# Outer products by state index on ScalarE, and the second batch's preparation placed earlier, in a clipped selective scan

### What is the reference?

```python
xr, gate = split(x @ W_in.T); xr = xr + t_emb
xc = silu(causal_depthwise_conv(xr, taps=4) + b_conv)
xn = layernorm(xc) * ln_g + ln_b                      # S = 128, d_inner = 256
Bm, Cm, dt = split(xn @ W_xproj.T, 3)                 # 16 states each
dt = tanh(dt @ W_dt.T + b_dt) * 0.01
Ad = 1.0 + dt * -tanh(A_log)
Bd = Bm * minimum(norm(xn), 1.0)
def step(h, (ad, bd, xt, ct)):                        # h: 16 states x 256 channels
    h = clip(h * ad[:, None] + bd[:, None] * xt[None, :], -10.0, 10.0)
    return h, einsum('n,nc->c', ct, h)
y = scan(step) + D * xn
out = x + (y * silu(gate)) @ W_out.T
```

### What was edited?

Unit by unit, the outer products move: before, VectorE made units 0, 2, 8, 9 and 10, GpSimd 1 and 3 to 7, ScalarE 11 to 15; after, VectorE makes 0 and 8, GpSimd 1 to 4 and 9, ScalarE 5 to 7 and 10 to 15. ScalarE makes one instruction for each of the 16 states of a batch entry, over all of its units of that entry, and these are spread between its copies of `HI`. The preparation of entry 1 begins earlier on VectorE (its statistics before `CT` of entry 0, its `PRJ` and `XN` between the scans of unit 0, its decays after the scans of unit 1), and TensorE has the transposes of entry 1 behind units 2, 3 and 4 where they stood behind 4, 5 and 6. `lower(1)` now comes ahead of `upper(2)`. GpSimd does `inverse_spread(1)` right after its first outer product and makes unit 9 after weighting unit 1.

```diff
--- before.py
+++ after.py
@@ -48,7 +48,7 @@
 XS_GAIN = (2, 1)
 NV = 4
 WARM = (8, 4, 2, 2, 5)
-ACT_UNITS = 11
+ACT_FIRST = (5, 10)
 NBANKS = 4
 
 COLS = [("wqin", D), ("qenc", B), ("bqin", 1), ("bqt", T_ITER), ("bpk", 1), ("bpv", 1), ("bk", 1), ("bq", 1),
@@ -225,16 +225,16 @@
 
         def e_engine(u):
 
-            if u >= ACT_UNITS:
+            if ACT_FIRST[u // UPB] <= u:
                 return "act"
-            return "dve" if u in (0, 2, 8, 9, 10) else "pool"
+            return "dve" if u in (0, UPB) else "pool"
 
         E_ORDER = {k: [u for u in range(UNITS) if e_engine(u) == k] for k in ("act", "pool", "dve")}
 
         def wait_e(eng, u):
             k = e_engine(u)
             if k == "act":
-                eng.wait_ge(s["e_act_ready"], NST)
+                eng.wait_ge(s["e_act_ready"], NST * (u // UPB + 1))
             elif k == "pool":
                 eng.wait_ge(s["e_pool_ready"], E_ORDER[k].index(u) + 1)
             else:
@@ -593,12 +593,12 @@
             turn_convolved(1)
             gate(1)
 
-            side = {0: lambda: rows_of_bc(0), 1: lambda: (weights_everywhere(0), linear_part(0)),
-                    4: lambda: (skip_part(0), add_linear(0), turn_decay(1)), 5: lambda: turn_products(1), 6: lambda: rows_of_bc(1),
-                    7: lambda: (weights_everywhere(1), linear_part(1)), 10: lambda: (skip_part(1), add_linear(1))}
+            side = {0: lambda: rows_of_bc(0), 1: lambda: (weights_everywhere(0), linear_part(0), lower(1)), 2: lambda: turn_decay(1),
+                    3: lambda: turn_products(1), 4: lambda: (skip_part(0), add_linear(0), rows_of_bc(1)),
+                    5: lambda: (weights_everywhere(1), linear_part(1)), 9: lambda: (skip_part(1), add_linear(1))}
             for u in range(UNITS):
                 upper(u)
-                if u >= 2:
+                if u >= 3:
                     lower(u - 1)
                 if u == 0:
                     project(1)
@@ -937,31 +937,29 @@
             input_weights(0)
             running_sums(0)
             next_outer()
+            spread(1)
+            moments(1)
             growth(0)
             output_weights(0)
-            spread(1)
-            moments(1)
-            next_outer()
             centre(1)
             scan(0, 0)
+            projections(1)
             scan(0, 1)
+            normed(1)
+            scan(0, 2)
             causal(0)
-            scan(0, 2)
-            projections(1)
             scan(0, 3)
 
-            between = [lambda: normed(1), lambda: None, lambda: None, lambda: step_times_a(1),
-                       lambda: decay(1), lambda: inverse_decay(1), lambda: None, lambda: products(1),
-                       lambda: first_part(1), lambda: left_over(1), lambda: (second_part(1), input_weights(1)), lambda: (growth(1), all_parts(1)),
-                       lambda: output_weights(1), lambda: None, lambda: None, lambda: running_sums(1)]
+            between = [lambda: step_times_a(1), lambda: decay(1), lambda: inverse_decay(1), lambda: None,
+                       lambda: None, lambda: None, lambda: products(1), lambda: first_part(1),
+                       lambda: left_over(1), lambda: (second_part(1), input_weights(1)), lambda: (growth(1), all_parts(1)), lambda: output_weights(1),
+                       lambda: None, lambda: running_sums(1), lambda: None, lambda: next_outer()]
             side = {8: lambda: (causal(1), gate(0, 0)), UPB + 4: lambda: gate(0, 1)}
             for u in range(1, UNITS):
                 for g in range(GU):
                     scan(u, g)
                     if between:
                         between.pop(0)()
-                if u in (4, 6, 7):
-                    next_outer()
                 if u in side:
                     side[u]()
             v.wait_ge(s["v_ready"], UNITS)
@@ -1088,21 +1086,24 @@
                 act.wait_ge(s["hi_product"], u + 1)
                 a_(HI[:, u, :], bank[u % NBANKS][:], ACT.Copy).then_inc(s["hi_ready"], 1)
 
-            def outer_state(b, n):
-
-                o = E[:, ACT_UNITS:UNITS, :].rearrange("p u (g n c) -> p (u g) n c", n=NST, c=CG)[:, :, n, :]
-                return a_(o, XN[:, b, (ACT_UNITS - b * UPB) * GU * CG:].rearrange("p (g c) -> p g c", c=CG), ACT.Copy, scale=BT[:, b, n:n + 1])
-
-            side = {0: lambda: keep_rows(0), 1: lambda: keep_weights(0), 2: lambda: step_size(1), 3: lambda: squares(1), 6: lambda: keep_rows(1), 7: lambda: keep_weights(1)}
+            def outer_states(b, a, z):
+
+                act.wait_ge(s["bt_ready"], b + 1)
+                act.wait_ge(s["xn_ready"], b + 1)
+                for n in range(a, z):
+                    o = E[:, ACT_FIRST[b]:(b + 1) * UPB, :].rearrange("p u (g n c) -> p (u g) n c", n=NST, c=CG)[:, :, n, :]
+                    a_(o, XN[:, b, (ACT_FIRST[b] - b * UPB) * GU * CG:].rearrange("p (g c) -> p g c", c=CG), ACT.Copy, scale=BT[:, b, n:n + 1]
+                       ).then_inc(s["e_act_ready"], 1)
+
+            outer_states(0, 0, 2)
+            side = {0: lambda: (keep_rows(0), step_size(1), outer_states(0, 2, 4)), 1: lambda: (keep_weights(0), squares(1), outer_states(0, 4, 7)),
+                    2: lambda: outer_states(0, 7, 11), 3: lambda: outer_states(0, 11, NST), 4: lambda: keep_rows(1),
+                    5: lambda: (keep_weights(1), outer_states(1, 0, 4)), 6: lambda: outer_states(1, 4, 8), 7: lambda: outer_states(1, 8, 12),
+                    8: lambda: outer_states(1, 12, NST)}
             for u in range(UNITS):
                 upper(u)
                 if u in side:
                     side[u]()
-                if 6 <= u < 10:
-                    if u == 6:
-                        act.wait_ge(s["bt_ready"], B)
-                    for n in range((u - 6) * NST // 4, (u - 5) * NST // 4):
-                        outer_state(1, n).then_inc(s["e_act_ready"], 1)
 
         @block.gpsimd
         def _(pool):
@@ -1159,14 +1160,20 @@
             pool.wait_ge(s["bt_ready"], 1)
             pool.wait_ge(s["xn_ready"], 1)
             outer(nc.gpsimd, E_ORDER["pool"][0]).then_inc(s["e_pool_ready"], 1)
+            inverse_spread(1)
+            for u in E_ORDER["pool"][1:4]:
+                outer(nc.gpsimd, u).then_inc(s["e_pool_ready"], 1)
             for c in range(OC):
                 reorder(0, c)
+            capped_norm(1)
             skip(0)
-            inverse_spread(1)
-            side = {3: lambda: reorder(1, 0), 4: lambda: reorder(1, 1), 5: lambda: skip(1)}
-            for u in E_ORDER["pool"][1:]:
-                outer(nc.gpsimd, u).then_inc(s["e_pool_ready"], 1)
-            capped_norm(1)
+            side = {3: lambda: reorder(1, 0), 4: lambda: reorder(1, 1), 5: lambda: skip(1),
+                    2: lambda: next_product().then_inc(s["e_pool_ready"], 1)}
+
+            def next_product():
+                pool.wait_ge(s["bt_ready"], B)
+                return outer(nc.gpsimd, UPB + 1)
+
             for u in range(UNITS - 1):
                 if u in side:
                     side[u]()
```

### What does the profiler show before the change?

One profiled execution on the slowest core, in us unless ns is written; L12 is line 12 of the kernel. 1 busy time (PEld: TensorE's weight loads), 2 busy tenths in 40 slices (PEclk: granted clock), 3 DMA queues, 4 the chain that ended last, 5 costly groups with the idle time before them and its releaser, 6 DMA issues.

```text
span 102.6 us, 1887 instructions; the slowest of 8 cores (98.2 to 102.6 us)
## 1 busy us (share of the span) xinstructions
PE 87.7 (85%) x659; PEld 69.2 (67%) x659; DVE 72.6 (71%) x230; ACT 37.9 (37%) x107; POOL 42.0 (41%) x69
## 2 busy tenths in 40 slices
PE   6970529999999899999999989899768969999961
PEld 2540229997888789987787948688546747788730
DVE  5130301468788789887867779969999999659981
ACT  5000201034363443535334393456037778224200
POOL 5000004000009500000000337999999999858930
PEclk9999755579999999999999999999999999999999
DMA  2988999400000000000000000000000000000001
GB/s 65 138 34 204 250 357 279 176 2 0 6 3 0 0 0 3 0 6 0 0 0 0 0 0 6 0 0 3 0 0 0 3 6 0 0 0 6 0 0 51
DMA packets 2305, 4.11 MB, mean 40 GB/s; under 512 B 276, under 2 KB 1444, under 8 KB 2296
## 3 DMA queue, kind: packets, MB, share of 16 engines
q1 hardware_dynamic: 1728, 3.41, 11.3%
q10 hardware_dynamic: 568, 0.58, 5.9%
HBM read 3.86 MB, written 0.13 MB: 39 GB/s over the span
## 4 chain that ended last, share of the span: by engine, by line
PE 55%; DVE 24%; DMA 12%; issue 4%; SPq 1%; ACT 1%; DVEq 0%
PE bank L279 53%; DVE V L913 13%; DMA W<-w 12%; DVE ES L699 2%; SPq L261 1%; PE bank L411 1%; DVE E L248 1%; DVE XN L628 1%; DVE WXG L625 1%; DVE HI L254 1%; DVE inv L831 1%; DVE TRI L625 1%; DVE adec L625 1%; ACT HI L978 1%; DVE p L844 0%
## 5 line engine op out<-in xcount | busy, mean ns | idle before, releaser
L913 DVE TENSOR_TENSOR_SCAN V<-bank,HI 128x128 f32<-128x128 f32 x64 | 22.1, 398 | 2.6 <-PE bank L279 2.5
L254 POOL TENSOR_TENSOR HI<-V,CR 128x256 f32<-128x256 f32 x30 | 21.9, 762 | 2.0 <-DVE V L913 2.0
L279 PE MATMUL bank<-TRI,E 128*128 128x128 f32 x128 | 17.6, 280 | 1.2 <-DVE E L248 1.2
L279 PEld LDWEIGHTS bank<-TRI,E 128*128 128x128 f32 x128 | 15.9, 191 | 3.5 <-issue 1.8
L978 ACT ACTIVATE HI<-bank 128x512 f32<-128x512 f32 x16 | 9.5, 595 | 14.4 <-PE bank L279 14.4
L279 PE MATMUL bank<-Y,BITS 128*128 128x512 bf16 x32 | 9.9, 380 | 0.3 <-ACT HI L978 0.3
L1145 POOL TENSOR_SCALAR root_of<-mv 128x1 f32<-128x1 f32 x2 | 0.5, 254 | 22.5 <-DVE mv L789 22.4
L279 PE MATMUL bank<-XC,W 128*128 128x128 f32 x44 | 9.5, 301 | 0.0
L699 DVE TENSOR_REDUCE ES<-bank 128x64 f32<-128x256 f32 x16 | 6.8, 424 | 2.8 <-PE bank L279 2.5
L279 PE MATMUL bank<-RI,L 68*128 68x256 f32 x32 | 8.7, 394 | 0.0
L279 PE MATMUL bank<-idle 128*128 128x512 bf16 x21 | 7.3, 489 | 1.0 <-DVE idle L630 1.0
(11 more groups left out here) (157 smaller groups left out, 174.5 us busy)
## 6 DMA issues: line engine op xcount, KB each, us to landing
ROWS<-rows SPq DMA_DIRECT2D x1, 912.0 KB, 10.8
W<-w SPq DMA_DIRECT2D x2, 256.0 KB, 7.0
W<-w SPq DMA_DIRECT2D x1, 512.0 KB, 11.3
W<-w SPq DMA_DIRECT2D x1, 384.0 KB, 12.6
W<-w SPq DMA_DIRECT2D x1, 320.0 KB, 10.4
W<-w SPq DMA_DIRECT2D x1, 192.0 KB, 12.5
W<-w SPq DMA_DIRECT2D x1, 160.0 KB, 9.1
RI<-ind ACTq DMA_DIRECT2D x1, 136.0 KB
```

The costliest lines, as they stand in the source:

```text
L254: return e.tensor_tensor(HI[:, u, own].rearrange("p (g t) -> p g t", g=groups), V[:, u % NV, own].rearrange("p (g t) -> p g t", g=groups), ...
L279: return nc.tensor.matmul(o, a, b, start=start, stop=stop, **k)
L913: x = nc.vector.tensor_tensor_scan(V[:, u % NV, gs], bank[u % NBANKS][:, gs], HI[:, u, gs], 0.0, ALU.max, ALU.min)
```

### How fast was the old version?

| what | value |
|---|---|
| time, median of 3 runs (lowest to highest) | 104.38 us (104.15 to 104.52) |
| the profiled execution's own time | 104.41 us |
| its span on the slowest core (core 2); all cores | 102.6 us; 98.2 to 102.6 us |
| busy: TensorE, VectorE, ScalarE, GpSimd | 87.7, 72.6, 37.9, 42.0 us |
| the 64 scans of `V` on VectorE | 22.1 us busy, 2.6 us idle before them |
| chain that ended last: TensorE, VectorE, DMA | 55%, 24%, 12% of the span |
| from 70 to 78 us, busy: TensorE, VectorE, ScalarE, GpSimd | 6.29, 8.00, 2.92, 7.83 us |
| from 86 to 94 us, busy: TensorE, VectorE, ScalarE, GpSimd | 8.00, 5.80, 2.90, 6.03 us |

### What was expected?

VectorE and TensorE were to alternate as the limit, TensorE setting the end after batch 1's output weights. 2.6 us plus 0.5 us, less 0.93, about 0.3 and 0.2 us, gave +1.6 us: 106.0 us, range 104.6 to 107.3 us.

### Did it help?

The kernel now needs 2.7% more time.

The changed kernel took 107.44 us (median of four runs) against 104.27 us before (also four runs, one more than in the table above). The ratio is 1.0269, 95% interval 1.0205 to 1.0333, so it is slower by 2.1 to 3.5 us. The profiled execution took 106.85 us, its slowest core (core 1) spans 105.1 us.

The account below looks back on a forecast made before the run.

Parts of the forecast that it names:

- The direction, by TensorE's order: TensorE, batch 1: three transposes now stand ahead of products the next scan needs; slower by over 0.3%, chance 0.82.
- The sizes of the three waits: VectorE idle about 1.3 us after the inverse decay, 0.9 us after the products, 1.7 us after the output weights.
- When the output weights come: Output weights of batch 1 at about 77.7 us, half a microsecond later than before, though placed one scan earlier.
- TensorE is two units behind from there and sets the end: After the output weights, TensorE begins unit 5 where it began unit 7: 2.6 us more, plus 0.5 us late.
- the waits of 0.93 and 0.30 us for outer products: TensorE's waits for outer products fall away, taking 0.93 us and about 0.3 us off the sum.
- VectorE's slack: At VectorE, 0.2 us of slack, taken off the sum of TensorE's delays.
- The sum, +1.6 us: TensorE's two more units and lateness, less outer-product waits and VectorE's slack: +1.6 us, so 106.0 us.
- The gain from fewer outer products on VectorE: Three outer products leave VectorE, two of them between scans: one costs 0.99 us, the pair about 1.5 us.
- the rival cause: Experiments' rival: ScalarE's added outer products, about 5 us, hold back copies of the upper bound; no chance given.
- The way to the other side: Prefetched preparation keeps VectorE fed, transposes find data ready, 102.7 us; faster by over 0.3%, chance 0.12.

### Why was the prediction right, and where it fell short?

The main cause of the measured outcome: on TensorE, which works its list in order, the preparation of the second batch entry was put ahead of the VectorE results that it needs, and the next units' products stood behind it. With that order put back (and ScalarE's two copies that follow it) and all else left as changed, the kernel took 103.0 us instead of 107.2 us, and the stage from the first triangular weights to the last scan 34.58 us instead of 39.50 us (36.05 us before the change).

- **The direction, by TensorE's order: right.** The prediction said that the three transposes of entry 1 would stop TensorE and starve the scans. The trace has VectorE's scans waiting 10.2 us for TensorE, 2.5 us before. The Trainium skill, in "Trainium Architecture — The Big Picture", section "Inside one NeuronCore", says that each engine has its own instruction stream and that engines meet only through semaphores. The trace agrees: TensorE stood 2.29 us ahead of the transpose of the output weights with the inputs of unit 5 ready; with that transpose behind unit 6 it had done the products and lower bounds of two units by the time that it came to it, 2.65 us later, and did not stop.
- **The sizes of the three waits: right for two, short for one.** Forecast 1.3, 0.9 and 1.7 us, measured 1.43, 1.35 and 1.80 us. The second was short in both of its terms: the cast that was to fill it took 0.25 us, where the prediction had taken it at about half a microsecond, its length before, and from the end of the running product to the next scan TensorE's part took 1.84 us (71.70 to 73.54) and not 1.66 us.
- **When the output weights come: right.** Forecast half a microsecond later than before; they start 15.32 us into the stage, 14.81 us before, +0.51 us.
- **TensorE is two units behind from there and sets the end: right.** It began unit 5 15.95 us into the stage (76.91 - 60.96), where it had begun unit 7 at 15.47 us (77.47 - 62.00). That costs 2 x 1.32 us and 0.48 us; the waits of 0.93 and 0.30 us for outer products did fall away. From the start of the last unit's products to the end of the stage it is 4.26 us in both traces, so the whole 3.45 us was lost on TensorE, and the 0.2 us that the prediction took off as VectorE's slack wasn't there.
- **The sum, +1.6 us: too small, the step that failed.** It had no term for the skip part of entry 1, which the change put behind unit 9 on TensorE, one unit earlier. The skip part needs the masked matrix that VectorE makes after the scans of unit 8, and those scans need the lower bound that TensorE issues right ahead of the skip part; TensorE stopped there for 1.69 us. With it: 0.48 + 2.64 + 1.69 - 1.23 = 3.58 us, against 3.45 us measured in the stage and 2.8 us in the timed ratio (2.1 to 3.5 us). The rest, 0.13 us, is by an estimate what a stop costs beyond its own length, since products that follow each other without one overlap by some 0.16 us (in the trace after, unit 15's start at 96.20, the lower bound ahead of them ends at 95.77 + 0.59 = 96.36): two stops fell away and one came. Put back behind unit 10, and nothing else, the skip part gave 1.06 us of the stage. So the time, 107.2 us, came to lie just under the top of the range, 107.3 us, and the median of all four runs, 107.44 us, just above it; that the range held owes something to luck.
- **The gain from fewer outer products on VectorE: true, and small.** Giving three of them to ScalarE and GpSimd, and nothing else, shortened the stage by 0.76 us; the time fell from 104.6 to 103.75 us. It isn't the full 1.5 us of the two instructions that stood between scans, since TensorE then waited 0.96 us at unit 10 for ScalarE's outer products. ScalarE's load, the rival cause, is thus a limit of the gain and not the cause of the loss.
- **The way to the other side, 102.7 us with VectorE kept fed, was the right picture of another order.** With TensorE's old order and the rest of the change the kernel took 103.0 us (ratio 0.982, 0.973 to 0.990).

What stays open is how the 0.71 us of the rest divides between VectorE's earlier preparation, the earlier lower bound of unit 1 and ScalarE's earlier start on entry 1; this wasn't tried apart.

### What carries over to other kernels?

When work is moved forward on several engines that each run their lists in order, ask of every item moved on one engine when its input is made on the other, and what stands behind it: an item placed before its input is ready costs its wait to everything behind it. Here two transposes, the rows and weights of B and C, and the skip part, together about 2 us of TensorE's time in the trace before, cost 4.92 us when they were placed one or two units too early. Look as well for an item whose input hangs on what the same engine issues right ahead of it. The skip part stood right behind the lower bound of unit 8, and its matrix is made after the scans that wait for this bound: 1.58 us passed between the two on VectorE, and with one unit of other work in between TensorE no longer stopped there.

### What did the runs show of the hardware?

- **TensorE's clock fell on some cores after the longest stop.** With the skip part alone put back, three cores of eight (1, 5 and 6, of both dies) lost a further 1.5 to 1.6 us at the stop ahead of the output weights' transpose. On core 6 TensorE had stood idle for 2.30 us, behind two earlier stops of 1.04 and 1.45 us; then the products of unit 5 took 1.92 us, against 1.05 us on core 4, which had the same three stops (1.04, 1.45 and 2.29 us):

```profile
77.89 0.38 PE L546 MATMUL bank<-W,BT 128*16 128x128 f32 x1 [2.30 <-DVE CT L622]
78.06 0.42 PE L547 MATMUL bank<-W,CT 128*16 128x128 f32 x1
78.27 1.92 PE L279 MATMUL bank<-TRI,E 128*128 128x128 f32 x8
```

  The stretches of that core (busy time by engine, then the granted clock) show the lower of the two levels, 1.2 GHz (granted clock 0.50), from 78.5 to 80.5 us, and full clock up to 77.5 us, for most of the stop (75.59 to 77.89 us):

```profile
75.50:77.50 2.00, 0.09 (x1) 0.00 (x0) 2.00 (x8) 0.00 (x0) 1.50 (x2) 1.00 0.00 0
77.50:78.50 1.00, 0.61 (x4) 0.54 (x5) 0.33 (x2) 0.00 (x0) 1.00 (x3) 0.64 0.00 0
78.50:79.50 1.00, 1.00 (x6) 1.00 (x6) 0.00 (x0) 0.37 (x1) 1.00 (x3) 0.50 0.00 0
79.50:80.50 1.00, 1.00 (x6) 0.57 (x4) 0.00 (x0) 0.00 (x0) 0.82 (x2) 0.50 0.00 0
```

  In the trace of the change itself, with the same stop of 2.29 us, the stage took 39.50 or 39.51 us on all eight cores, so none lost such time. It is one execution, and what sets these three cores apart and how often it happens stay open; a stop like this can cost more than its length. The Trainium skill, "TensorE: Matmul & The Clock Gate", Part 1, has the clock go back to its lower level after idleness; in this trace it did so on three cores, and on five it did not.
- **Some VectorE instructions took longer beside GpSimd's outer products.** The normalised activations of entry 1 (128 x 256, both tensor inputs in SBUF) took 1.33 us while GpSimd made outer products (63.97 to 67.27 us after the change), those of entry 0, with GpSimd idle, 0.48 us. The decay took 0.71 us beside GpSimd's outer products before, and 0.14 us after, when they had ended. First the rows after the change, then those before:

```profile
57.62 0.48 DVE L628 SCALAR_TENSOR_TENSOR XN<-CEN,root_y,ROWS 128x256 f32<-128x256 f32 x1
...
65.01 1.33 DVE L628 SCALAR_TENSOR_TENSOR XN<-CEN,root_y,ROWS 128x256 f32<-128x256 f32 x1
...
67.82 0.14 DVE L625 TENSOR_SCALAR adec<-tha 128x16 f32<-128x16 f32 x1
```

```profile
71.30 0.71 DVE L625 TENSOR_SCALAR adec<-tha 128x16 f32<-128x16 f32 x1
```

```profile
66.62 5.36 POOL L248 TENSOR_TENSOR E<-XN,BT 128x512 f32<-128x512 f32 x5
```

  The Trainium skill, "SBUF — State Buffer", section "Who interferes with whom", describes a port pair that the two engines share as an exclusive lock held for a whole instruction. The traces fit it; no run here separates it from another cause. The sizes of such steps, read in one order of work, didn't hold in the other.
- **A state's outer product on ScalarE grows little with its width:** 363 ns mean for 96 columns, 446 ns for 192, which is 0.86 ns for each further column. The Trainium skill, "ScalarE: Activation LUTs", section "What ACT_TABLE_LOAD costs", states 0.833 ns per element beside a fixed cost, and the trace agrees to within 0.03 ns.
